# Query rope two units behind its measure, and the closing norm, gather matrix and head norm moved into the run-out

**Profiler page.** How to read it: one execution, slowest core, us unless ns; L and a number is a source line. 1 busy time by engine, 2 the same in 40 slices (tenths; PEclk the granted TensorE clock), 3 DMA queues, 4 the chain that set the end, 5 groups by cost and what they waited for, 6 DMA issues and landing times. The chain is left out here.

```text
span 2598.5 us, 38041 instructions
## 1 busy us (share of the span) xinstructions
PE 2396.1 (92%) x12772; PEld 1795.4 (69%) x12772; DVE 1804.2 (69%) x3357; ACT 1477.4 (57%) x2980; POOL 1454.6 (56%) x1265
## 2 busy tenths in 40 slices
PE   7899848998999699999999999999999999999967
PEld 5553334444887578878878878878878878787753
DVE  3259554776336887787786786886887777778775
ACT  3400337563221768677676676686686676776713
POOL 2030363453003276867866866867778678778652
PEclk9999978998999899999999999999999999999989
DMA  4034201002100633333343243343343252352300
GB/s 172 14 95 127 88 1 65 1 1 72 51 33 33 185 111 113 122 123 119 107 130 119 92 126 116 114 134 110 100 143 113 87 160 90 99 170 91 104 20 33
DMA packets 147029, 245.58 MB, mean 95 GB/s; under 512 B 28055, under 2 KB 50581, under 8 KB 146581
## 3 DMA queue, kind: packets, MB, share of 16 engines
q1 hardware_dynamic: 146837, 243.15, 29.8%
HBM read 235.23 MB, written 7.34 MB: 93 GB/s over the span
## 5 line engine op out<-in xcount | busy, mean ns | idle before, releaser
L2123 ACT ACTIVATE mix<-mix,sc 128x128 f32<-128x128 f32 x1024 | 310.7, 389 | 3.1 <-DMA sc<-head_scal 2.9
L2293 DVE SCALAR_TENSOR_TENSOR feat<-ps,chan,feat 128x511 f32<-128x511 f32 (+2 forms) x384 | 283.6, 738 | 1.8
L2454 POOL TENSOR_TENSOR xend<-xdt,sc 128x384 f32<-128x384 f32 x128 | 106.8, 834 | 317.3 <-DVE xdt L2256 317.3
L98 PE MATMUL ps<-xt_hi,w_in_hi 128*128 128x512 f32 x640 | 267.2, 417 | 11.7 <-DVE featc L2293 3.6
L2282 DVE TENSOR_TENSOR mix<-mix,cb 128x512 f32<-128x512 f32 x256 | 270.4, 1061 | 1.2 <-ACT mix L2129 1.2
L100 PE MATMUL ps<-xt_hi,w_in_lo 128*128 128x512 f32 x640 | 253.7, 396 | 0.0
L99 PE MATMUL ps<-xt_lo,w_in_hi 128*128 128x512 f32 x640 | 253.7, 396 | 0.0
L2470 POOL TENSOR_TENSOR w_in_lo<-w_in_raw,w_in_hi 128x512 fp32r<-128x512 f32 x158 | 211.8, 1341 | 61.6 <-ACT w_in_hi L2078 61.6
L2327 DVE TENSOR_TENSOR y_lo<-y,y_hi 128x512 fp32r<-128x512 f32 x128 | 184.5, 1441 | 81.3 <-ACT y_hi L2139 81.0
L98 PE MATMUL ps<-xt_hi,w_g_hi 128*128 128x512 f32 x512 | 212.5, 415 | 3.2 <-DVE feat L2293 3.2
L1970 PE MATMUL ps<-w_o_hi,y_hi 128*128 128x512 f32 x512 | 207.4, 405 | 7.9 <-DVE y_lo L2327 4.4
(11 more groups left out here) (327 smaller groups left out, 5953.4 us busy)
## 6 DMA issues: line engine op xcount, KB each, us to landing
mix<-row_cum SPq DMA_DIRECT2D x128, 512.0 KB, 5.7
w_in_raw<-in_w_conv_in SPq DMA_DIRECT2D x160, 256.0 KB, 3.3
w_g_raw<-in_w_gate_in SPq DMA_DIRECT2D x128, 256.0 KB, 3.4
ecb<-row_ecum SPq DMA_DIRECT2D x256, 96.0 KB, 3.3
w_o_raw<-in_w_out SPq DMA_DIRECT2D x64, 256.0 KB, 3.0
w<-in_w_c2q SPq DMA_DIRECT2D x19, 768.0 KB, 4.3
w<-in_w_c2q SPq DMA_DIRECT2D x13, 512.0 KB, 3.7
f_w_int<-in_w_gate SPq DMA_DIRECT2D x11, 256.0 KB, 2.6
```

The lines of the kernel that those rows point to most:

```text
L98: pe.matmul(out, a_hi, b_hi, start=(n == 0), stop=False)
L2123: last = act.activation(m, m, ACT.Relu, bias=sc[:, b, CUM, z, 2 * i + e:2 * i + e + 1], scale=-1.0)
L2293: dve.scalar_tensor_tensor(out=to, in0=ps[:, j % 2, 0:S - back], scalar=chan[:, bb % B, j, K1 - 1 - back:K1 - back], in1=to, op0=ALU.mult, ...
```

**Old kernel.**

- median of 3 runs: 2601.31 us (2598.89 to 2604.6)
- profiled execution: 2600.28 us, span 2598.5 us
- granted TensorE clock, mean: 0.970
- busy share PE / DVE / ACT / POOL: 92% / 69% / 57% / 56%

**Computes.**

```python
x = x + layernorm(attention(layernorm(x)))      # 16 query heads, 4 key heads, head 64
x = x + layernorm(ffn(layernorm(x)))
x = x + layernorm(state_space(layernorm(x)))
x = x + layernorm(head_mlp(layernorm(x)))

# in attention, behind two convolutions of q and of k:
q = l2norm(q); k = l2norm(k) * key_temp
q = rope(q, cos, sin); k = rope(k, cos, sin)    # x1*cos - x2*sin, x1*sin + x2*cos

# head_mlp
t = layernorm(x)[:, perm].reshape(n, 16, 32)
t = einsum('bhd,hdm->bhm', t, up); t = gelu(t)
t = einsum('bhm,hmd->bhd', t, down)
out = t.reshape(n, 512)[:, argsort(perm)]
```

**Change tried.** It does four things. In the query rope `turn` (VectorE) comes two units behind `measure` and no longer one; the last four `weights` stand together behind the first four units. The outer transforms 3 to 7 stand inside the loop of the key rope and no longer behind it. In the run-out the pieces of the closing norm stand one step earlier and ahead of `low`, and the gather matrix is made in step 2, in buffers that outlast the stage. In the head MLP the norm of the first four tiles has four buffers and four accumulator banks and no longer two.

```diff
@@ -580,7 +580,7 @@
             late_rot = core.sem("a_late_rot")
             rope_done = core.sem("a_rope_done")
 
-            NK = NT
+            NK, AHEAD = NT, 3
             IN0, OUT1, IN1 = QT, 2 * QT, 3 * QT
             groups = [(0, 0, 0, BANK, 0), (0, 1, 0, BANK, 4), (1, 1, 0, BANK, 4), (1, 0, 0, BANK // 2, 0), (1, 0, BANK // 2, BANK, 4)]
             PHASES = (1, 0, 3, 2)
@@ -640,12 +640,10 @@
 
             def schedule(sums, outer_t, inner_t, weights, rope_k, store, evict, rope_q):
 
-                for c in range(3):
+                for c in range(AHEAD):
                     outer_t(c)
                 sums()
                 rope_k()
-                for c in range(3, QT):
-                    outer_t(c)
                 inner_t(0)
                 weights(8)
                 inner_t(1)
@@ -659,23 +657,20 @@
                     weights(r)
                 evict(0)
                 evict(1)
-                rope_q(0)
-                weights(28)
-                rope_q(1)
-                weights(29)
-                for v in range(2, 5):
+                for v in range(4):
                     rope_q(v)
-                weights(30)
-                rope_q(5)
-                weights(31)
+                for r in WEIGHTS[12:]:
+                    weights(r)
+                rope_q(4)
                 store(1)
-                rope_q(6)
-                rope_q(7)
+                for v in range(5, 8):
+                    rope_q(v)
                 for g in range(2, 5):
                     evict(g)
                     for v in range(4 * g, 4 * g + 4):
                         rope_q(v)
                 rope_q(NQ)
+                rope_q(NQ + 1)
 
             def nothing(*_):
                 return
@@ -917,14 +912,16 @@
                                 measure(u)
                             if u >= 1:
                                 turn(u - 1)
+                            if u < QT - AHEAD:
+                                outer_t(AHEAD + u)
                             if u < NK:
                                 scale_k(u)
 
                     def rope_q(v):
                         if v < NQ:
                             measure(NK + v)
-                        if v >= 1:
-                            turn(NK + v - 1)
+                        if v >= 2:
+                            turn(NK + v - 2)
 
                     schedule(sums, outer_t, inner_t, weights, rope_k, nothing, evict, rope_q)
 
@@ -973,7 +970,7 @@
                     def rope_q(v):
                         if v < NQ:
                             square(NK + v)
-                        if v >= 1:
+                        if 1 <= v <= NQ:
                             scale_q(NK + v - 1)
 
                     schedule(nothing, nothing, nothing, nothing, rope_k, store, evict, rope_q)
@@ -1307,6 +1304,15 @@
             self.w_in_raw = same.enter_context(nc.sbuf_tensor("w_in_raw", [P, W_RING, KD, P], F32))
         self.w_in_lo = keep("w_in_lo", [P, W_RING, KD, P], F32R)
         self.w_in_hi = keep("w_in_hi", [P, W_RING, KD, P], F32R)
+        with ExitStack() as same:
+            self.take = same.enter_context(nc.sbuf_tensor("m_take", [P, KD, D], F32R))
+            same.enter_context(nc.sbuf_tensor("m_take_gap", [P, GT, D], F32))
+            self.perm_row = same.enter_context(nc.sbuf_tensor("perm_row", [P, D], I32))
+            self.perm_rowf = same.enter_context(nc.sbuf_tensor("perm_rowf", [P, D], F32))
+            self.iota_col = same.enter_context(nc.sbuf_tensor("iota_col", [P, KD], F32))
+        self.perm_loaded = core.sem("s_perm_loaded")
+        self.perm_float = core.sem("s_perm_float")
+        self.take_done = core.sem("s_take_done")
         self.x_saved = nc.dram_tensor("x_saved", [P, NT, D], F32, kind="Internal").ap()
         self.ln = NormSems(core, "s")
         self.xt_low = core.sem("s_xt_low")
@@ -1669,7 +1675,7 @@
                         last.then_inc(st.dt_ready, 1)
 
 
-def state_space(core, st, w_conv_in, w_gate_in, w_out1, chan_wb, norm_w, c_keep):
+def state_space(core, st, w_conv_in, w_gate_in, w_out1, chan_wb, norm_w, c_keep, perm, c_iota):
 
     nc, ps, x = core.nc, core.ps, core.x
     row_cum = nc.dram_tensor("row_cum", [G1, HG, B * S], F32, kind="Internal").ap()
@@ -1879,6 +1885,11 @@
                     wait(sp, "proj_ready", g, 0, 0)
                     for bn in range(B):
                         sp.dma_start(st.x_old[bn], st.x_saved[:, bn * ZB:(bn + 1) * ZB, :]).then_inc(st.x_back, 16)
+                if not main and k == 1:
+                    wait(sp, "gate_ready", g, 0, 0)
+                    sp.dma_start(st.perm_row[:, :], perm.partition_broadcast(P)).then_inc(st.perm_loaded, 16)
+                    with nc.allow_non_contiguous_dma(reason="4 columns, once"):
+                        sp.dma_start(st.iota_col[:, :], c_iota[:, D:D + KD]).then_inc(st.perm_loaded, 16)
                 if first and k == 0:
                     channels(0)
                 if first and k == 6:
@@ -2409,35 +2420,42 @@
                 if later and k == 8:
                     accumulate(b - 1, 2)
                     accumulate(b - 1, 3)
+                if not main and k == 0:
+                    for t in range(ZB):
+                        dve.bn_stats(core.stats[:, t, :], acc[:, t, :]).then_inc(st.fin.stats, 1)
+                if not main and k == 1:
+                    for t in range(ZB):
+                        dve.wait_ge(st.fin.stats, t + 1)
+                        dve.bn_aggr(core.mv[:, t, :], core.stats[:, t, :]).then_inc(st.fin.aggr, 1)
+                    dve.wait_ge(st.fin.aggr, ZB)
+                    dve.tensor_scalar(core.vare[:, 0:ZB], core.mv[:, 0:ZB, 1], LN_EPS, None, ALU.add).then_inc(st.fin.vare, 1)
+                if not main and k == 2:
+                    dve.wait_ge(st.perm_loaded, 32)
+                    dve.tensor_copy(st.perm_rowf[:, :], st.perm_row[:, :]).then_inc(st.perm_float, 1)
+                    dve.wait_ge(st.perm_float, 1)
+                    for c in range(KD):
+                        dve.tensor_scalar(st.take[:, c, :], st.perm_rowf[:, :], st.iota_col[:, c:c + 1], None,
+                                          ALU.is_equal).then_inc(st.take_done, 1)
+                if not main and k == 3:
+                    dve.wait_ge(st.fin.rstd, 1)
+                    for t in range(ZB):
+                        dve.tensor_scalar(acc[:, t, :], acc[:, t, :], core.mv[:, t, 0:1], core.rstd[:, t:t + 1],
+                                          ALU.subtract, ALU.mult).then_inc(st.fin.scaled, 1)
+                if not main and k == 4:
+                    dve.wait_ge(st.x_back, 16 * B)
+                    for t in range(ZB):
+                        dve.wait_ge(st.fin.scaled, t + 1)
+                        dve.tensor_tensor(x[:, t, :], acc[:, t, :], st.x_old[0][:, t, :], ALU.add).then_inc(st.fin.added, 1)
                 if i7 is not None:
                     low(bb7, i7)
                 if main and b == 0:
                     for f in CUT.get(k - 1, ()):
                         cut_out(f)
-                if not main and k == 1:
-                    for t in range(ZB):
-                        dve.bn_stats(core.stats[:, t, :], acc[:, t, :]).then_inc(st.fin.stats, 1)
-                if not main and k == 2:
-                    for t in range(ZB):
-                        dve.wait_ge(st.fin.stats, t + 1)
-                        dve.bn_aggr(core.mv[:, t, :], core.stats[:, t, :]).then_inc(st.fin.aggr, 1)
-                    dve.wait_ge(st.fin.aggr, ZB)
-                    dve.tensor_scalar(core.vare[:, 0:ZB], core.mv[:, 0:ZB, 1], LN_EPS, None, ALU.add).then_inc(st.fin.vare, 1)
-                if not main and k == 4:
-                    dve.wait_ge(st.fin.rstd, 1)
-                    for t in range(ZB):
-                        dve.tensor_scalar(acc[:, t, :], acc[:, t, :], core.mv[:, t, 0:1], core.rstd[:, t:t + 1],
-                                          ALU.subtract, ALU.mult).then_inc(st.fin.scaled, 1)
                 if not main and k == 5:
-                    dve.wait_ge(st.x_back, 16 * B)
-                    for t in range(ZB):
-                        dve.wait_ge(st.fin.scaled, t + 1)
-                        dve.tensor_tensor(x[:, t, :], acc[:, t, :], st.x_old[0][:, t, :], ALU.add).then_inc(st.fin.added, 1)
-                if not main and k == 6:
                     for t in range(ZB):
                         dve.wait_ge(st.fin.added, t + 1)
                         dve.bn_stats(core.stats[:, t, :], x[:, t, :]).then_inc(st.fin.stats, 1)
-                if not main and k == 7:
+                if not main and k == 6:
                     for t in range(ZB):
                         dve.wait_ge(st.fin.stats, ZB + t + 1)
                         dve.bn_aggr(core.mv[:, t, :], core.stats[:, t, :]).then_inc(st.fin.aggr, 1)
@@ -2515,8 +2533,8 @@
                     cut_gate(bbg, j)
                 if i is not None:
```

(53 more changed lines are left out.)

**Effect.** The edit saved 1.5% of the run time.

| | before | after |
|---|---|---|
| median | 2602.46 us (4 runs) | 2564.34 us (2561.05 to 2566.38, 4 runs) |
| profiled execution, span | 2600.28, 2598.5 us | 2566.38, 2564.6 us |
| granted TensorE clock, mean | 0.970 | 0.975 |

The ratio of after to before is 0.9854, 95% interval 0.9837 to 0.9871: 38 us faster. The forecast was counted from a median of three runs before, 2601.31 us.

What follows compares the result with a forecast made beforehand. The prediction took a relay among VectorE, GpSimd and ScalarE to bound the query rope. Gains of 32 (query rope), 5.7 (key rope) and 6 us (run-out and head norm), about 44 us, gave 2557 us, range 2547 to 2573.

Steps and rivals of the forecast that it cites:

- main term: Query rope: combining two units behind makes GpSimd's own work the period, with less TensorE waiting; 30 to 33 us gained.
- only briefly: Query rope: TensorE ends its passes early enough to hold the evictions only briefly; no separate size given.
- Key rope: Key rope: outer transforms fill VectorE's waits and TensorE's 5.74 us wait goes; 5.7 us gained.
- Run-out: Run-out: first statistics fall into idle VectorE time, GpSimd's power leaves the last y tile's path; accumulation about 3 us earlier.
- The step that failed: Run-out: the last low part, which waited 4.67 us, comes some 2 us earlier.
- Head norm: Head norm: gather matrix off the path and four norms no longer waiting on transposes; about 3 us gained.
- The strongest way to the other side: Query rope and run-out: buffers keep the relay, extra VectorE pieces eat the tail's gain; about 2602 us; chance of same 0.02.

**Why the prediction was right, and where its terms were not.**

The forecast was 2557 us, range 2547 to 2573, faster; measured were 2564.34 us, 38 us under before. The range held and the mechanism of the main term was right; of the four terms one was a third too small and one had the wrong sign. The sum was 32 us for the query rope, 5.7 for the key rope, 3 for the run-out and 3 for the head norm, 44 together; the traces have 28.6, 8.7, a loss of 2.2, and 2.6, less 4.7 in the attention scores and 0.8 more elsewhere, 34 together. It was luck that the key rope's 3.0 us too little made up for nearly all of the query rope's 3.4 too much.

**Main cause: the relay in the query rope.** A relay bound it: VectorE measures a unit of heads, GpSimd takes a power, ScalarE scales, GpSimd makes two products, and VectorE combines them and only then measures the next unit. Before, VectorE waited 2.65 us for GpSimd in ten of the twelve eight-head units (1.62 us in most four-head ones), and units that followed each other took 4.89 us (3.06). With the combination two units behind they take 3.43 us (1.8 to 2.1), and the stretch from the first weight mix to the last combination went from 202.8 to 174.2 us. With the distance put back to one, the changed kernel took 2576.99 us, 12.7 more, and the wait was back at 2.66 us. With the distance kept and the weight mixes put back between the units it took 2560.79 us and kept 26.8 of the 28.6 us. The two do not add: the mixes together give 13.4 us without the distance and 1.8 with it. Both let TensorE end its passes about 10 us earlier (166.4 us behind the first mix before, 156.2 to 157.1 with either or both), and that can be had only once. The other 18.4 us lie behind TensorE's end, where it stands idle while the rope runs on, 37.3 us before and 18.9 after; the distance alone gives 17.6 of them and the mixes alone 3.2.

**Size of that term.** The forecast had 30 to 33 us, the traces 28.6. It took GpSimd's period as 1.75 us of power and two products of 0.7 us, 3.2 us, in all twelve eight-head units. Where they follow each other closely, it is 3.43: the second product takes 0.99 us instead of 0.73 and the power 1.81, while one of VectorE's own products beside them takes 0.96 instead of 0.42. The forecast's durations came from rows in which VectorE stood waiting beside that product. The Trainium skill, page "SBUF — State Buffer", section "SBUF: two separate sides", states that VectorE instructions with two inputs in SBUF and GpSimd instructions take a shared pair of ports in turn, each for a whole instruction; these rows agree. Only four of the distances between combinations are 3.43 us, and three are 3.1, so this explains about 1 us. The forecast also had TensorE hold the evictions "only briefly"; ahead of the third VectorE waits 5.59 us for it, and before it did not wait there. No run tells how much of the shortfall that is.

**Key rope: mis-sized, 5.7 forecast, 8.7 measured in the traces.** The forecast gave back only TensorE's idle 5.74 us. Behind that wait TensorE ran 5.5 us at a granted clock of 0.50 (its level of 1.2 GHz) and did 7 matmuls, where the changed kernel does 14 in the same time at 1.00. That is another 2.75 us, and the wait took it along. With the outer transforms put back behind the loop the kernel took 2569.76 us, 5.4 us over the changed one; three executions without a trace cannot tell 5.4 from 8.7, since the scores alone vary by 6.3 us between executions.

**Run-out: wrong sign, 3 us of gain forecast, 2.2 us of loss measured.** The step that failed is the one by which the last low part comes some 2 us earlier. It counted GpSimd's power off the path, which is right, and put the price of the VectorE pieces moved ahead of the last low part at nothing. At their old lengths that could hold, since 2.48 us of additions fit into the 4.67 us that this part waited. But moved one step forward they run beside GpSimd: the four additions take 5.23 us instead of 2.48, the four scalings 4.30 instead of 2.86, and the last low part, which before waited 4.67 us for its input, now waits for them in VectorE's own order. With these two pieces put back to their old steps and the earlier statistics, power and gather matrix kept, they took 2.48 and 2.87 us, the run-out 3.0 us less than in the changed kernel and 0.9 less than before, and the kernel 2557.86 us, the lowest median of all (its interval, ratio 0.9819 to 0.9851, overlaps the changed kernel's 0.9837 to 0.9871, so it is the run-out in the trace that shows the gain). With all pieces kept in their new steps but behind the low part, 1.2 us came back.

**Head norm: right.** 3 us were forecast; the stretch from the first norm to the last addition is 2.6 us shorter in the changed kernel and 2.6 to 3.6 in the five others. The gather matrix (1.67 us and its cast) is off the path. The run-out and the head norm alone, on the kernel before, gave 2.8 us (ratio 0.9991, 0.9982 to 1.0001) where 6 were forecast, and by the traces 0.2: nearly all of the 38 us come from the attention.

**Not foreseen: the scores.** The stretch of the attention scores took 198.4 us in the trace before and 203.1 after, though no instruction of it is changed. It needs no cause in the change: another kernel with the same instructions up to there took 196.8 us, another 203.1. The first large difference is one group of eight matmuls that takes 3.79 us in one and 1.99 in the other, at a granted clock of 0.50 and of 1.00. This may be what spreads single executions (2553.82 to 2563.87 us for one kernel), and part of why the two traces show 34 us of gain and the medians 38; with one trace for each kernel neither is shown, nor that the change has no part in it.

**The strongest way to the other side** was that the buffers keep the relay as it was and that VectorE's extra pieces eat the run-out's gain, which would have left 2602 us. The second half came true: the run-out lost. The buffers did not hold the relay: with two buffers for `unit` and one for `rot` GpSimd is never held for them in a row of the steady units, where its instructions follow each other without a wait.

What stays open: how much of the 6 us in the scores depends on the gap that TensorE has before them (37.3 us before, 18.9 after). The traces do not follow it: with a gap of 34.1 us they took 201.9 us, with 19.7 us 198.2, and with the same 18.9 us 196.8 and 203.1. No kernel varied that gap alone.

**What to carry to other kernels.**

When an engine waits in every unit for a partner that itself waits in the same unit, look at the partner's own busy time per unit: that, and not the sum around the ring, is the period once the consumer stands one more unit behind, if the buffers allow it. Two changes that remove the same wait do not add, so price them together. Before moving an addition or a scaling of VectorE into another place, look at what GpSimd does there; and count a TensorE wait at its length plus what the lower clock behind it costs.

**What the runs showed of the hardware.**

- VectorE and GpSimd beside each other: an addition of two 128x512 f32 tiles takes 0.68 us alone and up to 1.77 us beside GpSimd's two-input instructions, a scaling of one such tile 0.53 and up to 1.51; in the query rope GpSimd's product goes from 0.73 to 0.99 us. The batch statistics, with one input, took 2.46 us for four beside a GpSimd instruction and without one. The SBUF page of the Trainium skill, in the section named above, calls the shared pair an exclusive lock; an addition that waits for a GpSimd instruction of 1.0 to 1.6 us and then takes its 0.68 agrees.
- After 5.7 us of idle time TensorE ran 5.5 us at a granted clock of 0.50; without the idle time it stayed at 1.00. Behind the 5.00 us wait of the third pass the granted clock was 0.65 over the 5.64 us that TensorE then ran, behind the wait of 2.75 us it was 1.00.
- TensorE's clock in a stretch of short bursts differs between executions of the same instructions: the scores took 196.8 us in one and 203.1 in two others. The Trainium skill, page "TensorE: Matmul & The Clock Gate", section "What's actually happening", states that the same kernel runs a different number of matmuls at the low clock from one run to the next; these runs agree, in a stage far behind the kernel's start.
